# Decoder layer on one core: turns placed between a gate's matmuls, and a new order of the last gate's products

## The edit

In the iterations that have all of mixing, cross attention and feed forward, the turns of `prob` stand one by one behind the first matmuls of the second product of gates 3 to 6, and the eight turns of `h3` stand behind the matmuls of gate 9's up product, two each behind the first two. The arithmetic and the number of instructions of TensorE stay. For gate 9 VectorE multiplies by the up product first and weighs with the experts' weights after that.

```diff
...
         comb_stored = sig("comb_stored", 16)
         comb_loaded = [sig(f"comb_loaded{n}", 32) for n in range(2)]
         tanh_done = sig("tanh_done", MID)
-        opened = sig("opened", PAIRS)
+        opened = sig("opened", PAIRS - 1)
         gated_done = sig("gated_done", MID)
         mid_hi = sig("mid_hi", MID)
         mid_split = sig("mid_split", MID, MID)
...
                 dve.scalar_tensor_tensor(to, to, 1.0, score.bank(f"g{j}")[:], ALU.add,
                                          ALU.mult).then_inc(score.taken.sem, 1)
                 dve.wait_ge(score.taken.sem, score.is_taken(it, f"g{j}"))
-                if j >= NSH and not late:
+                if NSH <= j < MID - 1 and not late:
                     loaded = comb_loaded[2 * (j - NSH) // PAIRS]
                     dve.wait_ge(loaded.sem, loaded.at(b, 32))
                     dve.tensor_tensor(to, to, comb_rows[:, j - NSH], ALU.mult).then_inc(opened.sem, 1)
...
             def pass_gate(it, b, j, late=False):
 
                 to = gate_slot(j, late)
-                if j >= NSH and not late:
+                if NSH <= j < MID - 1 and not late:
                     dve.wait_ge(opened.sem, opened.at(b, j - NSH + 1))
                 dve.wait_ge(rows.ready.sem, rows.is_ready(it, f"u{j}"))
                 dve.scalar_tensor_tensor(to, to, X_MID / (2 * (X_H * X_W) ** 2), rows.bank(f"u{j}")[:], ALU.mult,
                                          ALU.mult).then_inc(rows.taken.sem, 1)
                 if j >= NSH and late:
                     return
+                if j == MID - 1:
+                    weigh_gate(it, b, j)
+                    return
                 dve.wait_ge(rows.taken.sem, rows.is_taken(it, f"u{j}"))
                 dve.sem_inc(gated_done.sem, 1)
 
-            def weigh_gate(it, b, j):
+            def weigh_gate(it, b, j, late=False):
 
                 loaded = comb_loaded[2 * (j - NSH) // PAIRS]
                 dve.wait_ge(loaded.sem, loaded.at(b, 32))
                 dve.wait_ge(rows.taken.sem, rows.is_taken(it, f"u{j}"))
-                to = gate_slot(j, True)
+                to = gate_slot(j, late)
                 dve.tensor_tensor(to, to, comb_rows[:, j - NSH], ALU.mult).then_inc(gated_done.sem, 1)
 
             def gate(it, b, j, late=False):
...
                     if j == 1:
                         take_comb(it)
                     for i in LATE_AFTER.get(j, ()):
-                        weigh_gate(it, b, i)
+                        weigh_gate(it, b, i, late=True)
                 add_y(b)
 
             def route(it, b):
...
                                             ident[:])
                     last.then_inc(turned.ready.sem, 1)
 
-            def turn_halves(it, use, src, made, b, second=None):
+            def begin_halves(it, use):
 
                 pe.wait_ge(turned.taken.sem, turned.is_free(it, f"{use}.1"))
                 turned.fill(pe, it, f"{use}.0")
                 turned.reached[(id(pe), True)] = turned.order.index(f"{use}.1") + 1
+
+            def turn_block(it, use, src, made, b, n):
+
+                c, k = ((0, 0), (1, 0), (2, 0), (3, 0), (2, 1), (3, 1), (0, 1), (1, 1))[n]
+                pe.wait_ge(made.sem, made.at(b, c // 2 + 1))
+                last = pe.transpose(turned.bank(f"{use}.{k}")[:, P * c:P * c + P], src[:, c, P * k:P * k + P], ident[:])
+                if n in (3, 5):
+                    last.then_inc(turned.ready.sem, 1)
+
+            def turn_halves(it, use, src, made, b, second=None):
+
+                begin_halves(it, use)
                 for c in range(C):
                     if c % 2 == 0:
                         if second and c:
...
                 pe.matmul(to[:, n - P:n], ident16[:], future[:], start=False, stop=True,
                           skip_group_check=True).then_inc(score.ready.sem, 1)
 
-            def turn_probs(it, b, c):
-                turned.fill(pe, it, f"pt{c}")
-                pe.wait_ge(prob_ready.sem, prob_ready.at(b, c + 1))
-                for t in range(c + 1):
-                    last = pe.transpose(turned.bank(f"pt{c}")[:, P * t:P * t + P], prob[:, c % 2, P * t:P * t + P],
-                                        ident[:])
-                last.then_inc(turned.ready.sem, 1)
+            def turn_prob(it, b, c, t):
+
+                if t == 0:
+                    turned.fill(pe, it, f"pt{c}")
+                    pe.wait_ge(prob_ready.sem, prob_ready.at(b, c + 1))
+                last = pe.transpose(turned.bank(f"pt{c}")[:, P * t:P * t + P], prob[:, c % 2, P * t:P * t + P], ident[:])
+                if t == c:
+                    last.then_inc(turned.ready.sem, 1)
 
             def attend(it, c):
                 turned.fill(pe, it, f"p{c}")
...
                                             parts(w_gu, k, slice(2 * P * j + at, 2 * P * j + at + P)),
                                             parts(h3T, k, slice(None)), start=(k == 0), stop=(k == K2 - 1))
                     last.then_inc(banks.ready.sem, 1)
+
+            def gate_up_turning(it, b, j):
+
+                halves = ((0, score, f"g{j}"), (P, rows, f"u{j}"))
+                if j == AHEAD:
+                    halves = halves[::-1]
+                if j == MID - 1:
+                    begin_halves(it, "h3")
+                for (at, banks, use), second in zip(halves, (False, True)):
+                    banks.fill(pe, it, use)
+                    n = 0
+                    for k in range(K2):
+                        for a, m in ((0, 0), (0, 1), (1, 0)):
+                            last = pe.matmul(banks.bank(use)[:],
+                                             w_gu[:, a, k, 2 * P * j + at:2 * P * j + at + P], h3T[:, m, k],
+                                             start=(n == 0), stop=(n == 2 * 3 - 1))
+                            if n == 2 * 3 - 1:
+                                last.then_inc(banks.ready.sem, 1)
+                            if second and j < AHEAD + C and n <= j - AHEAD:
+                                turn_prob(it, b, j - AHEAD, n)
+                            if second and j == MID - 1:
+                                turn_block(it, "h3", h3, h_ready[2], b, n)
+                                if n < 2:
+                                    turn_block(it, "h3", h3, h_ready[2], b, 2 * 3 + n)
+                            n += 1
 
             def turn_comb(it):
 
...
                 if c == 6:
                     pe.wait_ge(w_lo, len(pieces))
                 for j in range(AHEAD, MID):
-                    if d and m and j == MID - 1:
-                        gate_up(it, j, some=slice(0, 1))
-                        turn_halves(it, "h3", h3, h_ready[2], it - 1)
-                        gate_up(it, j, some=slice(1, 2))
+                    if d and m and (j < AHEAD + C or j == MID - 1):
+                        gate_up_turning(it, it - 1, j)
                     elif d:
                         gate_up(it, j)
                     if m:
                         at = j - AHEAD
-                        if at < C:
-                            turn_probs(it, it - 1, at)
+                        if at < C and not d:
+                            for t in range(at + 1):
+                                turn_prob(it, it - 1, at, t)
                         if first and j in CONTEXT_BEFORE:
                             context(*CONTEXT_BEFORE[j])
                         if d and 0 <= at - 1 < C:
```

## What the kernel has to compute

```python
# x, ctx: (8, 512, 256) f32
x = x + attn(layernorm(x))           # 16 heads: softmax over positions of x @ W_A.T, rolled
                                     # into Toeplitz weights on x @ W_V.T, then W_O, b_O
# cross attention, causal
Q = layernorm(x) @ WQ;  K = ctx @ WK;  V = ctx @ WV
x = x + softmax(Q @ K.T / 16 + mask) @ V
# feed forward, h = layernorm(x)
out = sum_n (silu(h @ wg_s[n]) * (h @ wu_s[n])) @ wd_s[n]        # 2 shared, 128 wide
comb = top-2 of softmax(h @ router_w) over 16 experts, normalised
out += sum_e comb[:, e] * (silu(h @ wg_r[e]) * (h @ wu_r[e])) @ wd_r[e]   # 64 wide
x = x + out
```

## Baseline

| what | before |
|---|---|
| time, median of 3 runs | 587.58 us (587.07 to 589.52) |
| profiled execution, and its span | 587.6 us, 587.6 us |
| PE busy | 556.6 us (95%) |
| DVE busy | 443.4 us (75%) |
| ACT, POOL busy | 235.1 us (40%), 181.9 us (31%) |
| L1110, weighing a gate with experts' weights, x56 | 44.9 us, mean 801 ns, median 692 ns |
| L1118, times the up product, x72 | 49.1 us, mean 682 ns |

### Its profile

One profiled execution on the slowest core, in us unless ns is written; L12 is line 12 of the kernel. 1 busy time (PEld: TensorE's weight loads), 2 busy tenths in 40 slices (PEclk: granted clock), 3 DMA queues, 4 the chain that ended last, 5 costly groups with the idle time before them and its releaser, 6 DMA issues. The chain is left out here.

```text
span 587.6 us, 13723 instructions
## 1 busy us (share of the span) xinstructions
PE 556.6 (95%) x5164; PEld 378.9 (64%) x5164; DVE 443.4 (75%) x1132; ACT 235.1 (40%) x463; POOL 181.9 (31%) x223
## 2 busy tenths in 40 slices
PE   6888889999999999999999999999999999999997
PEld 5566567566685666766686667666766666566455
DVE  5858688768975788868886898769876777677754
ACT  3555544443344243343344333342443323432332
POOL 4215150222532145123523333224421341223123
PEclk8979999999999999999999999999999999999999
DMA  8995595892439913595439831892269226400251
GB/s 251 291 362 191 182 387 171 183 348 99 109 79 230 343 34 89 122 268 178 108 76 241 258 107 54 176 345 79 67 135 301 77 78 123 87 2 1 72 111 37
DMA packets 90737, 94.75 MB, mean 161 GB/s; under 512 B 28224, under 2 KB 76224, under 8 KB 90432
## 3 DMA queue, kind: packets, MB, share of 16 engines
q1 hardware_dynamic: 90688, 94.09, 57.1%
HBM read 75.66 MB, written 12.12 MB: 149 GB/s over the span
## 5 line engine op out<-in xcount | busy, mean ns | idle before, releaser
L652 POOL TENSOR_TENSOR mid<-gated,mid 128x512 f16<-128x512 f32 x72 | 86.4, 1200 | 242.8 <-ACT mid L813 242.7
L813 ACT ACTIVATE mid<-gated 128x512 f16<-128x512 f32 x72 | 45.1, 626 | 108.5 <-DVEq L1123 108.5
L145 PE MATMUL wide<-w_d,mid 128*128 128x256 f16 x288 | 78.6, 273 | 0.0
L147 PE MATMUL wide<-w_d,mid 128*128 128x256 f16 x288 | 78.5, 273 | 0.0
L146 PE MATMUL wide<-w_d,mid 128*128 128x256 f16 x288 | 78.5, 273 | 0.0
L1104 DVE SCALAR_TENSOR_TENSOR gated<-gated,score 128x512 f32<-128x512 f32 x72 | 49.1, 682 | 36.4 <-ACT gated L808 35.2
L145 PE MATMUL score<-h3T,w_gu 128*128 128x512 f16 x160 | 60.7, 380 | 0.9 <-DVEq L125 0.8
L146 PE MATMUL rows<-h3T,w_gu 128*128 128x512 f16 x160 | 60.7, 380 | 0.0
L145 PE MATMUL rows<-h3T,w_gu 128*128 128x512 f16 x160 | 60.7, 380 | 0.0
L147 PE MATMUL score<-h3T,w_gu 128*128 128x512 f16 x160 | 60.7, 379 | 0.0
L146 PE MATMUL score<-h3T,w_gu 128*128 128x512 f16 x160 | 60.7, 379 | 0.0
(11 more groups left out here) (224 smaller groups left out, 1372.7 us busy)
## 6 DMA issues: line engine op xcount, KB each, us to landing
toep<-z_scratch SPq DMA_DIRECT2D x14, 2048.0 KB, 17.7
stage<-comb_scratch SPq DMA_DIRECT2D x32, 512.0 KB, 8.5
toep<-z_scratch SPq DMA_DIRECT2D x4, 1024.0 KB, 11.6
x_bo<-in_x SPq DMA_DIRECT2D x8, 512.0 KB, 11.6
x_in<-in_xr SPq DMA_DIRECT2D x7, 512.0 KB, 11.6
qT<-q_scratch SPq DMA_DIRECT2D x7, 512.0 KB, 3.9
vx<-v_scratch SPq DMA_DIRECT2D x7, 512.0 KB, 5.3
out<-x_out SPq DMA_DIRECT2D x7, 512.0 KB, 3.0
```

The source lines that it names most:

```text
L145: pe.matmul(out, stationary[0], moving[0], start=start, stop=False, **kw)
L147: return pe.matmul(out, stationary[1], moving[0], start=False, stop=stop, **kw)
L652: pool.tensor_tensor(mid_slot(j, 1, late), gate_slot(j, late), mid_slot(j, 0, late), ALU.subtract).then_inc(mid_split.sem, 1)
L813: act.activation(mid_slot(j, 0, late), gate_slot(j, late), ACT.Copy).then_inc(mid_hi.sem, 1)
```

## On the chip

The kernel needs nearly the same time, 0.32% less.

The kernel after the change takes 586.68 us (median of 20 runs, 584.92 to 588.12); the kernel before takes 588.24 us beside it (20 runs, 586.02 to 590.82). The ratio is 0.9968, with a 95% interval from 0.9958 to 0.9977: faster, by about 1.9 us or 0.3% (the two medians differ by 1.6 us). The profiled execution took 588.12 us with a span of 586.3 us; it is the longest of its kernel.

A forecast was written before the change was run, and what follows sets the result against it. TensorE was taken to bound the kernel, busy 95% of the span. From 587.6 us, less 4.0 for the closed hole, plus 0.9 for the fourth turn's wait, 0 for the moved turns: 584.5 us, range 582.0 to 588.0.

The forecast's parts named there:

- The turns save no time on TensorE: All 126 moved turns: each holds TensorE 0.11 us, as a lone transpose behind a 512-column matmul already does; term 0.
- The hole before the logits closes: Last gate, up product first: h3T starts about 0.95 us earlier, TensorE's 0.62 us idle closes; -4.0 us over seven iterations.
- The turn of the fourth probabilities waits for its bank: One matmul into the up product: 0.4 us wait for VectorE's probT op, net +0.15 us in five to seven iterations, +0.9 us.
- The other way that the forecast named: Early turns wait on probabilities or banks in several gates, 0.8 us per iteration, closed hole reopens: 593.2 us; slower, chance 0.06.

## Looking back

### Why the prediction was right, and which term was too small

The change put TensorE's turns between matmuls of 512 columns and let VectorE, in the last gate, multiply by the up product before weighing with the experts' weights. The forecast was 584.5 us from 587.6, 3.1 us less, in a range of 582.0 to 588.0. Measured were 586.68 us and a ratio of 0.9968, 1.9 us less. Range and sign held; the gain was forecast too large, and of its two bands the forecast gave the wider chance, 0.52, to a gain of over 0.5%, and 0.42 to the one that came. Its gain was 0.5 us too small and its cost 1.7 us too small, so a part of the two errors cancelled.

The main cause of the gain: before, VectorE's weighing of the last gate (its product with the experts' weights) took 1.55 us instead of 0.69, because it began 0.08 to 0.16 us into a pass of GpSimd (1.62 us in the first two of seven iterations, 1.54 to 1.55 in the others) and could not get on until that ended. That delayed the split of h3T, the turned third norm that the router's logits read, and left TensorE idle about 0.75 us before the router's logits in each of seven iterations. The new order puts an op that reads PSUM beside GpSimd's pass, and the weighing after it. With the order alone the kernel took 583.96 us, ratio 0.9913; with the order untouched, and GpSimd merely kept waiting until the weighing was done, 584.57 us, ratio 0.9932. The Trainium skill, "SBUF — State Buffer", section "SBUF: two separate sides", says that VectorE and GpSimd share one pair of ports, taken whole by whoever starts first, and that a VectorE op with two inputs in SBUF needs it against a GpSimd op that reads SBUF. The traces agree: the weighing (two SBUF inputs) ended 0.55 us after GpSimd's pass both at 1.55 us (291.31 against 290.76) and at 0.77 us (290.41 against 289.86), while the up product, with one input in PSUM, took 0.69 us wholly beside that pass. Where the weighing began first, 0.17 us ahead of a pass in other gates of the trace before, it took 0.69 us and the pass 1.54 instead of 1.15.

Point by point:

- The turns save no time on TensorE: right. A turn holds it 0.11 us in either place, but 0.16 where it comes first behind a wait. With the turns moved alone the kernel was slower, 589.56 us, ratio 1.0019; with all but the fourth probabilities' turn between matmuls, and the new order, it took 584.12 us against 583.96 with the order alone, and a round of the loop 62.21 us against 62.11.
- The hole before the logits closes, worth 4.0 us: right in kind and slightly small. The holes sum to 5.2 us before and 0.75 after, so 4.5 us came back. The forecast took 0.62 us, the idle time that the trace prints after the last matmul has drained; from start to start the hole was 0.78.
- The turn of the fourth probabilities waits for its bank until VectorE's probT op, which reads the turned probabilities before them, is done, but half of that was there before, net +0.15 us in five to seven iterations, +0.9 us: right in kind, and this is the step that was mis-sized. Measured were 0.54 to 0.62 us lost in front of that turn in five iterations (0.14 and 0.49 in the other two) and 0.05 to 0.06 more on the first turn, where 0.17 to 0.27 were lost behind it before in six of seven: +0.43 us in a round of the loop, +2.6 us in all. The forecast took the wait from 272.2 to the op's end at 272.60, 0.38 us by the rows, and left out three things: the turn started 0.13 us after the op had ended, the first turn behind the wait held TensorE 0.05 us longer than a turn in the stream, and the op itself ended 0.10 us later against TensorE (0.48 us after the turn was due), because the early turn inside the product of gate 3, the first gate with a turn, delays that product's end, and ScalarE and VectorE behind it, by 0.11. The old wait behind the turn, 0.24 us, was taken off rightly: 0.38 + 0.10 + 0.13 + 0.05 - 0.24 = 0.42. With only the fourth turn put back behind its product, the kernel took 584.12 us, ratio 0.9926, and 0.3 us less in a round.
- The other way that the forecast named, early turns that wait in several gates, 593.2 us: did not happen. In the iterations with all three parts only the fourth turn waits.

The two sizes together: -4.5 + 2.6 = -1.9 us, as the ratio of 20 runs to 20 has it (its interval: 1.4 to 2.5 us). The profiled spans differ by 1.3 us only. One wait for mixT's transfer in the last of the seven iterations was 1.34 us after and 0.30 before, 1.0 us more; 0.4 us the other way lie in the filling of the pipeline, and small differences of other waits make up the rest. The wait for mixT was 0.3 us in the one profile of before and 1.0 to 1.4 in all five others; whether that is chance or comes with any shift of the schedule was not tried.

### What to carry to other kernels

Before placing work earlier on the engine that sets the time, look up when its buffer comes free, not only when its data are ready: the early fourth turn paid for its place, 0.67 us in a round instead of 0.24, and there was nothing to gain by it, since the lone turn behind a wide matmul in the old trace already had the same price. A small op put inside a product also delays whoever waits for that product's end, here by 0.11 us, though the engine itself loses nothing. When an op has a maximum of twice its median, look at what runs beside it; giving the neighbouring engine or the op another place can be worth more than the move itself. And measure a hole of TensorE from start to start of its matmuls, because the idle time in a row leaves out the drain.

### What the runs showed of the hardware

VectorE's op of 128x512 f32 with both inputs in SBUF took 0.69 us alone and 1.55 us when it began 0.15 us after a GpSimd pass of 1.15 us had begun; it ended 0.55 us after that pass, so VectorE was held back and not merely slowed. In five of the six traces there are 29 such meetings (in the sixth GpSimd waits for the last gate's weighing, and there is none): the op began 0.08 to 0.95 us into the pass, ended 0.54 to 0.55 us after it, and the pass took 1.15 to 1.16 us. Where the VectorE op began first, by 0.17 us, it took 0.69 us and GpSimd's pass 1.54, as here before the change:

```profile
282.00 0.69 DVE L1110 TENSOR_TENSOR gated<-gated,stage 128x512 f32<-128x512 f32 x1
...
282.17 1.54 POOL L652 TENSOR_TENSOR mid<-gated,mid 128x512 f16<-128x512 f32 x1
```

An f32 turn of 128 x 128 holds TensorE 0.11 us, as long as an f16 matmul of 256 columns (0.109 us), both alone behind a wide matmul and between two of them; its longer weight load (141 ns against 98 for f16) makes no hole in the stream. The first turn behind a wait held it 0.16 us.

A wait that the profile gives as 0.45 us of idle time cost TensorE 0.61 us between the starts of the matmuls around it, and one of 0.62 us cost 0.78. The Trainium skill, "Perfetto Trace Analysis", section "Tensor Engine Instruction (MATMUL, LD_WEIGHTS)", says that the end of a matmul in the profile is estimated and not observed; the 0.16 us by which both pairs differ fits that.
